# Product-key stage: first group's similarities, short lists and sums of pairs moved into the last batches of the attention in front

### What does this kernel compute?

```python
x = x + _L2_xattn_ref(_layernorm(x), ctx_1024, ...)      # stage a2
x = x + _L2_ffn_ref(_layernorm(x), ...)                  # stage f2

def _L2_ffn_ref(h, Wg, bg, Wu, bu, Wd, bd, Wq, keys, down_embed, up_embed):
    q = (h @ Wq).reshape(b, t, 2, 4, 64)
    sim = einsum('btphn,hkpn->pbthk', q, keys)           # 2 x 4 heads x 64 keys
    sc, ix = top_k(sim, 8)                               # the short lists
    all_sc = sc[0][..., :, None] + sc[1][..., None, :]   # 64 sums of pairs
    scores, pk = top_k(all_sc.reshape(b, t, 4, 64), 8)
    idx = take_along_axis(all_ix, pk)                    # experts, of 512
    w = silu(einsum('btd,bthkd->bthk', h, down_embed[idx])) * softmax(scores)
    experts = einsum('bthk,bthkd->btd', w, up_embed[idx])
    return silu(h @ Wg + bg) * (h @ Wu + bu) @ Wd + bd + experts
```

### Which lines change?

The product-key stage's statistics are in two parts (24 and 8 tiles). For its first group, normalisation, turn, similarities (now in four banks, 0, 3, 4 and 5), short lists and best lists are called from the loops of the attention in front; GpSimd starts its sums when the last scores are made. Group 1 is normalised by ScalarE in place of VectorE. The second part's Ln and Exp are put after the second tile's exponentials, its scale before the fourth tile's weighing, and one load of ScalarE's table is left out.

```diff
--- before.py
+++ after.py
@@ -172,7 +172,7 @@
         HAS_ROW = {"a1": 0, "a2": 1, "a3": 2, "f2": 3}
         LN0 = 12
         EARLY = 24
-        LN_PARTS = {"a0": ((0, LN0), (LN0, N_TILES)), "f1": ((0, EARLY), (EARLY, N_TILES)),
+        LN_PARTS = {"f2": ((0, EARLY), (EARLY, N_TILES)), "a0": ((0, LN0), (LN0, N_TILES)), "f1": ((0, EARLY), (EARLY, N_TILES)),
                     "f3": ((0, EARLY), (EARLY, N_TILES)), "a1": ((0, 16), (16, N_TILES)),
                     "a2": ((0, 20), (20, N_TILES)), "a3": ((0, 20), (20, N_TILES))}
         LN_STEPS = 10
@@ -595,6 +595,8 @@
             for b in range(B + 2):
                 if b < B:
                     ST(b)
+                if b == B - 1 and nxt.s == "f2":
+                    nxt.turn0(pe, query_taken(L, B))
                 if 1 <= b <= B:
                     PV(b - 1, 0)
                 if b + 2 < B:
@@ -607,11 +609,13 @@
                     MX(b + 2, 1)
                 if 1 <= b <= B:
                     PV(b - 1, 1)
-                if b == B and nxt.early:
+                if b == B and nxt.early and nxt.s != "f2":
                     nxt.logits0(pe)
                 if b >= 2:
                     O(b - 2)
-                if b == B - 1 and nxt.early:
+                if b == B - 1 and nxt.s == "f2":
+                    nxt.logits0(pe)
+                elif b == B - 1 and nxt.early:
                     nxt.turn0(pe, query_taken(L, B))
                 turn_ahead(b)
 
@@ -811,6 +815,8 @@
                     mx(b + 2, 1)
                 if b == 1:
                     ln_rstd_dve(dve, s, 1)
+                if b == B and nxt.s == "f2":
+                    nxt.tops0(dve)
                 if 1 <= b <= B:
                     norm(b - 1)
                 if b == B - 2 and early:
@@ -1752,12 +1758,69 @@
         WHOLE = (0,)
         FOLDS = GT + len(WHOLE)
 
+        SIM0 = (0, 3, 4, 5)
+        def f2_top(dve, G, t):
+            dve.wait_ge(S("f2_sim"), 4 * G + t + 1 + 2)
+            if t == 0 and not (isinstance(G, int) and G == 0):
+                dve.wait_ge(S("f2_mw"), 16 * G)
+            settle(dve)
+            for c in range(8):
+                dve.max(top2x[:, t, c, :] if c < 4 else top2y[:, t, c - 4, :], sim[:, t * 512 + c * 64:t * 512 + (c + 1) * 64])\
+                    .then_inc(S("f2_t1"), 1)
+            dve.wait_ge(S("f2_t1"), 32 * G + 8 * t + 8)
+            dve.tensor_tensor(pair2[:, t].rearrange("p h (a b) -> p h a b", a=8),
+                              top2x[:, t, :, :].unsqueeze(3).to_broadcast([P, NH2, 8, 8]),
+                              top2y[:, t, :, :].unsqueeze(2).to_broadcast([P, NH2, 8, 8]), ALU.add)\
+                .then_inc(S("f2_t2"), 1)
+        def f2_best(dve, G, t):
+            dve.wait_ge(S("f2_t2"), 4 * G + t + 1)
+            settle(dve)
+            for h in range(NH2):
+                dve.max(lead2[:, t, h, :], pair2[:, t, h, :]).then_inc(S("f2_t3"), 1)
+        ahead_f2 = Ahead("f2")
+        ahead_f2.norm0 = lambda dve: normalise(dve, "f2", 0, 0)
+        ahead_f2.turn0 = lambda pe, free: turn(pe, "f2", 0, 0, free)
+        def f2_sims0(pe):
+            pe.wait_ge(S("f2_simw"), 1)
+            pe.wait_ge(hs("pt"), hat("a2", "pt") + 2 * B)
+            pe.wait_ge(sem("f2", "hT"), at("f2", "hT") + 1)
+            for t in range(GT):
+                pe.matmul(bank(SIM0[t]), hT[:, 0, t * P:(t + 1) * P], simw[:, :], start=True, stop=True)\
+                    .then_inc(S("f2_sim_ps"), 1)
+        def f2_first_act(act):
+            act.sem_inc(S("f2_sim"), 2)
+            take_turned(act, "f2", 0, 0)
+            act.wait_ge(hs("kv"), hat("a2", "kv") + B)
+            for t in range(GT):
+                act.wait_ge(S("f2_sim_ps"), t + 1)
+                act.activation(sim[:, t * 512:(t + 1) * 512], bank(SIM0[t]), ACT.Copy).then_inc(S("f2_sim"), 1)
+            normalise_act(act, "f2", 1, 1)
+        def f2_tops0(dve):
+            dve.wait_ge(hs("pt"), hat("a2", "pt") + 2 * B)
+            for t in range(GT):
+                f2_top(dve, 0, t)
+        def f2_best0(dve):
+            for t in range(GT):
+                f2_best(dve, 0, t)
+        ahead_f2.logits0, ahead_f2.first_act = f2_sims0, f2_first_act
+        ahead_f2.tops0, ahead_f2.gates0 = f2_tops0, f2_best0
         def f2_pe(pe, a3):
             s = "f2"
 
-            def T(G, j, first=False):
-                if not first:
-                    pe.wait_ge(S("f2_sim"), 4 * G + 2)
+            def T(G, j):
+                pe.wait_ge(S("f2_sim"), 4 * G + 2)
                 turn(pe, s, G, j)
 
             def sims(G, j, t):
@@ -1766,10 +1829,6 @@
                 pe.matmul(bank(0), hT[:, j, t * P:(t + 1) * P], simw[:, :], start=True, stop=True)\
                     .then_inc(S("f2_sim_ps"), 1)
 
-            pe.wait_ge(S("f2_simw"), 1)
-            T(0, 0, first=True)
-            for t in range(GT):
-                sims(0, 0, t)
             T(1, 1)
             for t in range(GT):
                 sims(1, 1, t)
@@ -1866,10 +1925,8 @@
 
         def f2_act(act, a3):
             s = "f2"
-            act.sem_inc(S("f2_sim"), 2)
             act.sem_inc(S("f2_sl"), 1)
             act.sem_inc(S("f2_sg"), 1)
-            take_turned(act, s, 0, 0)
 
             def sims(G, t, before=None):
                 act.wait_ge(S("f2_sim_ps"), 4 * G + t + 1)
@@ -1910,15 +1967,15 @@
                                          scale=rstd[:, ds(4 * g + t, 1)], bias=shifted[:, ds(4 * g + t, 1)])
                 ins.then_inc(sem(s, "normed"), 1)
 
-            for t in range(GT):
-                sims(0, t)
             take_turned(act, s, 1, 1)
-            act.preload_act_table_set("natural_log_exp_and_others")
             logs(0)
             logz(0)
             for t in range(GT):
                 exps(0, t)
+                if t == 1:
+                    ln_finish_act(act, s, 1)
                 sims(1, t, 0)
+            act.wait_ge(sem(s, "ln"), at(s, "ln") + 2 * LN_STEPS)
 
             def body(g, j, one_more, two_more):
                 act.wait_ge(S("f2_pwT"), 4 * g + 1)
@@ -2010,6 +2067,8 @@
                     for t in range(1, GT):
                         pairs(G + 1, t, G)
 
+            pool.wait_ge(hs("st_ps"), hat("a2", "st_ps") + B)
             for t in range(GT):
                 pairs(0, t)
             with pool.Fori(0, N_GROUPS - 1) as g:
@@ -2022,29 +2081,12 @@
             s = "f2"
             dve.sem_inc(S("f2_aT"), 1)
             dve.sem_inc(S("f2_pwT"), 1)
-            normalise(dve, s, 0, 0)
-            normalise(dve, s, 1, 1)
 
             def top(G, t):
-
-                dve.wait_ge(S("f2_sim"), 4 * G + t + 1 + 2)
-                if t == 0 and not (isinstance(G, int) and G == 0):
-                    dve.wait_ge(S("f2_mw"), 16 * G)
-                settle(dve)
-                for c in range(8):
-                    dve.max(top2x[:, t, c, :] if c < 4 else top2y[:, t, c - 4, :], sim[:, t * 512 + c * 64:t * 512 + (c + 1) * 64])\
-                        .then_inc(S("f2_t1"), 1)
-                dve.wait_ge(S("f2_t1"), 32 * G + 8 * t + 8)
-                dve.tensor_tensor(pair2[:, t].rearrange("p h (a b) -> p h a b", a=8),
-                                  top2x[:, t, :, :].unsqueeze(3).to_broadcast([P, NH2, 8, 8]),
-                                  top2y[:, t, :, :].unsqueeze(2).to_broadcast([P, NH2, 8, 8]), ALU.add)\
-                    .then_inc(S("f2_t2"), 1)
+                f2_top(dve, G, t)
 
             def best(G, t):
-                dve.wait_ge(S("f2_t2"), 4 * G + t + 1)
-                settle(dve)
-                for h in range(NH2):
-                    dve.max(lead2[:, t, h, :], pair2[:, t, h, :]).then_inc(S("f2_t3"), 1)
+                f2_best(dve, G, t)
 
             def less_best(G):
                 dve.wait_ge(S("f2_t3"), 16 * G + 16)
@@ -2085,14 +2127,12 @@
                     .then_inc(S("f2_tt"), 1)
 
             dve.memset(tots2[:, :, NH2], -float(NH2)).then_inc(S("f2_tz"), 1)
-            for t in range(GT):
-                top(0, t)
-            for t in range(GT):
-                best(0, t)
             less_best(0)
             z(0)
             shift(0)
             for t in range(GT):
+                if t == 3:
+                    ln_rstd_dve(dve, s, 1)
                 weigh(0, t)
 
             def body(g, j, one_more, two_more):
@@ -2638,7 +2678,7 @@
                                 W["f2_keysT"][0:64, c * NK2:(c + 1) * NK2], start=True, stop=True)
             ins.then_inc(S("bvwo"), 1)
 
-        ahead = {"f1": ahead_f1, "f2": Ahead("f2"), "f3": ahead_f3}
+        ahead = {"f1": ahead_f1, "f2": ahead_f2, "f3": ahead_f3}
 
         block = ctx.enter_context(nc.Block())
 
@@ -2678,7 +2718,6 @@
             heads_dve(dve, heads["a1"], a1, ahead["f1"])
             f1_dve(dve, a2)
             heads_dve(dve, heads["a2"], a2, ahead["f2"])
-            ln_finish_dve(dve, "f2")
             f2_dve(dve, a3)
             heads_dve(dve, heads["a3"], a3, ahead["f3"])
```

(1 more changed line is left out.)

### Where does the old version spend its time?

One profiled execution on the slowest core, in us unless ns is written; L12 is line 12 of the kernel. 1 busy time (PEld: TensorE's weight loads), 2 busy tenths in 40 slices (PEclk: granted clock), 3 DMA queues, 4 the chain that ended last, 5 costly groups with the idle time before them and its releaser, 6 DMA issues. The chain is left out here.

```text
span 1215.6 us, 21191 instructions
## 1 busy us (share of the span) xinstructions
PE 964.3 (79%) x7160; PEld 640.0 (53%) x7160; DVE 837.4 (69%) x2167; ACT 643.5 (53%) x1132; POOL 462.9 (38%) x448
## 2 busy tenths in 40 slices
PE   5868810578988997899669999998889886939995
PEld 3653310554556674454326666676645573627774
DVE  4586699857885664677679999999578856314332
ACT  3424568855643454565267877775466531114442
POOL 5610000002210003345099999994111230635443
PEclk9898965779999998999859999998899978969998
DMA  7000000064000000000000000000000000223331
GB/s 276 1 1 1 1 0 0 1 196 134 2 2 1 1 1 1 1 1 2 1 0 1 2 0 0 0 0 1 1 1 2 2 1 1 93 86 91 97 82 26
DMA packets 24235, 33.78 MB, mean 28 GB/s; under 512 B 3484, under 2 KB 20389, under 8 KB 23888
## 3 DMA queue, kind: packets, MB, share of 16 engines
q1 hardware_dynamic: 20720, 26.20, 7.1%
q0 software_dynamic: 3424, 6.38, 1.5%
HBM read 18.34 MB, written 15.98 MB: 28 GB/s over the span
## 5 line engine op out<-in xcount | busy, mean ns | idle before, releaser
L785 DVE TENSOR_REDUCE hq<-psum 128x16 f32<-128x1024 f32 x96 | 114.6, 1221 | 82.0 <-PE psum L519 44.2
L1975 POOL TENSOR_TENSOR big<-big 128x512 f32<-128x512 f32 x128 | 128.6, 1044 | 19.8 <-ACT big L1880 19.8
L429 POOL TENSOR_TENSOR big<-big,w_const 128x256 f32<-128x256 f32 x48 | 36.5, 762 | 260.1 <-PE psum L565 228.3
L1903 ACT ACTIVATE psum<-big,tmp 128x512 f32<-128x512 f32 x128 | 84.9, 686 | 18.9 <-DVE big L2072 16.2
L2580 DVE SCALAR_TENSOR_TENSOR big<-psum,big 128x128 f32<-128x128 f32 x118 | 36.1, 348 | 85.5 <-issue 65.7
L2072 DVE SCALAR_TENSOR_TENSOR big<-big,tmp,psum 128x512 f32<-128x512 f32 x128 | 90.5, 744 | 5.5 <-ACT psum L1903 2.5
L675 ACT ACTIVATE big<-psum 128x1024 f32<-128x1024 f32 x64 | 62.0, 1021 | 54.5 <-PE psum L549 54.5
L790 DVE RECIPROCAL big<-psum 128x256 f32<-128x256 f32 x48 | 84.0, 1751 | 6.1 <-PE psum L565 5.9
L2282 POOL DMA_INDIRECT out<-big x59 | 58.0, 982 | 69.5 <-DVE big L2590 36.9
L1985 POOL TENSOR_TENSOR big<-big 128x1024 f32<-128x1024 f32 x32 | 75.3, 2364 | 11.6 <-DVE big L2072 11.6
L1443 PE MATMUL psum<-f_downT,tmp 128*128 128x128 f32 x192 | 24.9, 293 | 68.0 <-DVE tmp L1326 68.0
(11 more groups left out here) (311 smaller groups left out, 2640.3 us busy)
## 6 DMA issues: line engine op xcount, KB each, us to landing
rows<-pad SPq DMA_DIRECT2D x1, 7670.0 KB, 34.1
big<-rows SPq DMA_DIRECT2D x59, 130.0 KB
tmp<-in_pack_f SPq DMA_DIRECT2D x1, 2051.0 KB, 9.7
w_f<-in_pack_f SPq DMA_DIRECT2D x1, 1280.0 KB, 12.5
tmp<-in_pack_once SPq DMA_DIRECT2D x1, 960.0 KB, 7.1
out<-big POOLq DMA_INDIRECT x59
X<-in_x SPq DMA_DIRECT2D x1, 768.0 KB, 5.2
w_a<-in_pack_a SPq DMA_DIRECT2D x3, 256.0 KB, 8.0
```

Of the source, the lines that this page charges most:

```text
L785: dve.tensor_reduce(nm, psum[:, 1 + 2 * t:3 + 2 * t, :].rearrange("p c (r l k) -> p (c r) l k", r=2, k=SK), AX.X, ALU.max, negate=True).th ...
L1903: act.activation(bank(EX_BANK + h % 2), ssum[t][:, h * 512:(h + 1) * 512], ACT.Exp, bias=shift2[:, t * NH2 + h:t * NH2 + h + 1]).then_inc( ...
L1975: ins = pool.tensor_tensor(ssum[t][:, h * 512:(h + 1) * 512].rearrange("p (i j) -> p i j", i=ROWS2), st[:, 0, h, 0:ROWS2].unsqueeze(2).to_ ...
```

### How fast was the old version?

| | |
|---|---|
| median of 3 runs | 1217.52 us (1216.44 to 1219.08) |
| the profiled execution | 1217.4 us, span 1215.6 us |
| mean granted TensorE clock | 0.898 |
| busy over the span | PE 964.3 us (79%), DVE 837.4 (69%), ACT 643.5 (53%), POOL 462.9 (38%) |
| 593 to 598 us | PE busy 3.06 of 5.00, DVE 3.49, ACT 0, POOL 0, clock 1.00 |
| 598 to 603 us | PE 0 of 5.00, DVE 3.85, ACT 0.46, POOL 0, clock 0.65 |
| 603 to 608 us | PE 3.22 of 5.00, DVE 1.27, ACT 1.19, POOL 0.13, clock 0.50 |
| 608 to 614 us | PE 4.44 of 6.00, DVE 3.44, ACT 1.19, POOL 6.00, clock 0.50 |
| 614 to 620 us | PE 4.63 of 6.00, DVE 4.69, ACT 2.48, POOL 6.00, clock 0.50 |
| 620 to 626 us | PE 1.07 of 6.00, DVE 4.03, ACT 4.88, POOL 5.77, clock 0.50 |

### What was expected?

GpSimd was taken to bound the product-key stage. VectorE's chain summed to a first weighing 9.5 us earlier, less perhaps 0.3 for a new wait and ScalarE's small operations; predicted 1208.4 us, range 1205.5 to 1212.5.

### What happened to the run time?

The edit hardly moved the run time (-0.43%).

| | before | after |
|---|---|---|
| median of 20 runs | 1219.12 us (1212.98 to 1223.53) | 1213.57 us (1207.71 to 1220.27) |
| ratio, 95% interval | | 0.9957 (0.9939 to 0.9975) |
| the profiled execution | 1217.4 us, span 1215.6 us | 1215.35 us, span 1213.6 us |
| mean granted TensorE clock | 0.898 | 0.895 |

What follows compares the result with a forecast made beforehand.

Steps and rivals of the forecast that it cites:

- GpSimd sets the stage's pace, and the change is worth what it brings forward the first fold: Product-key stage: GpSimd needs some 28 us per group of four tiles; its first fold had waited for VectorE's weighing until 625.34.
- The turn of group 0 adds 3.0 to batch 14: Attention's tail: group 0's scale, normalisation and turn (0.7) ahead of batch 14's product move its reciprocal from 590.41 to 593.4.
- Short lists 6.6, the rest of the chain as in the rows: VectorE after batch 14's reciprocal: normalisation 2.2, residual and statistics 1.6, lists with pair sums 6.6, batch 15 2.2, best lists 2.1.
- the sum: VectorE's chain added up from 590.41 to the first weighing: 612.8 against 622.32, 9.5 us earlier.
- Variance 0.8: VectorE's chain ahead of the first weighing: variance takes 0.8 us, after residual 1.6 and before logarithm steps and first exponential 2.3.
- out of the way: GpSimd starts near 596 and ends its 16 sums near 612, after which VectorE's chain decides.
- The second part's scale, 1.2 us, meets GpSimd in its folds and costs little: At tile 3 of the product-key stage: scale of 1.2 us while GpSimd is still in its folds, so little cost.
- the way to the other side: Attention's tail: TensorE waits for group 0's rows, clock halves, tail grows over 10 us, 1220 us; chance of slower 0.03.

Runs made afterwards that it cites:

- the second trace of before: The kernel before, unchanged, run again for another trace: 1220.80 us, batch 13's reciprocal at 583.62, distances behind it 1.56 us longer.

### Why the prediction fell short

The main cause: the change puts VectorE's small operations on the second part's statistics (8 tiles) beside GpSimd's sums of pairs, and there they are held. With the ten operations left out the kernel took 0.9886 of the time before, with the same ten moved into a stretch in which GpSimd idles 0.9876 (0.9851 to 0.9900), against 0.9957 (0.9939 to 0.9975) with them where the change puts them: some 9 to 10 us of 1219 hang on where ten operations of 0.2 us stand. This is not a matter of which clock an execution got: with the ten moved, five executions with a mean clock of 0.904 to 0.908 have a median of 1201.86 us, with them where the change puts them the ten at 0.903 to 0.908 have 1210.08.

The holds are not the only thing that could have closed the gap to the forecast. With the ten left in place and only the first group's turn (TensorE's transposes of its normalised rows) put back behind batch 14's products, the kernel took 0.9908 (0.9882 to 0.9935), some 6 us less than with the change as it is. But the turn's delay stood in the forecast at about its size, and the holds did not stand in it at all.

Point by point, each step of the prediction in short form (a plus sign counts in us from the start of batch 13's reciprocal, the last large VectorE instruction ahead of the change):

- "GpSimd sets the stage's pace, and the change is worth what it brings forward the first fold." Right wherever VectorE kept up: from the first fold to the second group's there were 28.66 us before, 28.41 with the operations moved, 28.43 with only the scale moved. In the kernel after it was 34.68, since GpSimd waited 0.76 and 5.18 us for VectorE.
- "The turn of group 0 adds 3.0 to batch 14." It was 2.5 where the clock stayed at full speed (reciprocal at +6.82 against +4.36), 3.8 in the profiled execution, whose clock fell to 0.61 while TensorE waited for the rows. The price was about right, for what it delays by itself. Putting the turn back brought the first fold 3.1 us forward and cut GpSimd's waits inside the first group from 5.94 us to 2.94, 6 us together, as much as the times show. Why those waits shrank with it was not tested.
- "Short lists 6.6, the rest of the chain as in the rows." The lists took 5.94 (595.85 to 601.79). With the turn 0.8 us longer than forecast and the lists 0.7 shorter, the variance began at +23.64, where the sum had +23.65 (609.7 less 586.05). That this comes out so exactly is luck: the two misses cancel.
- "Variance 0.8", on VectorE, with GpSimd "out of the way". This is the first step that failed. From the first of the six operations to the first one of the next step it took 4.35 us (607.69 to 612.04), with four of them at 0.85 to 1.29. The first weighing came at +30.25, where the sum had +26.75 (612.8 less 586.05), and those 3.5 us are all of the difference. The trace before had these operations at the old seam, 0.18 to 0.21 us each with GpSimd idle; moving GpSimd's sums forward was the very change. By the forecast's own figures the two overlap: it had the variance from 609.7 to 610.5 and the end of GpSimd's sums near 612.
- "The second part's scale, 1.2 us, meets GpSimd in its folds and costs little." This is the second. It took 4.2 us (624.05 to 628.23) and met not the folds but the next group's sums behind them (622.91 to 626.95) and the addition after those. It made ScalarE wait 3.97, and GpSimd was the engine that waited in the end. With the turn put back, the same hold cost GpSimd 2.94 us, with the clock at 1.00 from 628 on; in the profiled execution of the kernel after it was 5.94, with TensorE at 0.52 and 0.63 from 632 to 640. The other 3 us go along with the clock; no run changed the clock alone, so this share is read from two traces and not shown. In the times the scale's place counts for less: with only the scale moved, executions at the higher clock took as long as those of the kernel after (1210.19 against 1210.08), those at the lower clock 3 us less (1214.87 against 1217.80).
- The clock was named as the way to the other side, in the tail. There it cost about 1.3 us in the traced execution (3.8 against 2.5). The larger fall came later, in the first group's multiplication, where it was back at 1.00 only from 640 on, as in the kernel before; with the ten operations moved it was back from 624 on. Executions differ: 1217.80 us is the median of nine at 0.893 to 0.896, 1210.08 that of ten at 0.903 and more. So half of the executions gain nearly what was forecast and half little; the clock alone was not varied, and why an execution falls on one side was not traced.

The Trainium skill has the mechanism, in "SBUF — State Buffer", section "SBUF: two separate sides": the port pair that VectorE and GpSimd share is "an exclusive lock, not a bandwidth split", taken for the whole instruction by whichever starts first, and on VectorE's side only operations with two SBUF inputs (beside a GpSimd operation that reads SBUF) or in a two-port mode need it. The traces agree in who is held: the variance's L224 to L228 and the scale's L243 to L249 read SBUF twice, while the MAX8 of the short lists (four in 0.60 us) and the additions with one PSUM operand (0.42 us, as with GpSimd idle) ran through beside the same sums. L230, with one SBUF input, was held 1.30 us beside GpSimd's bias in the kernel with the turn put back; that agrees only if it ran in a two-port mode, which no trace shows. In how long they are held, the rule and the measurement differ, and the measurement decides: by the rule a held operation gets in at the end of the instruction under way, as it did in the kernel after, but with the sums made in instructions of 0.57 us one waited 6.36 us, for all that remained. In the trace before, too, one operation of 0.2 us took 4.16 at 820.84.

What stays open: with all ten moved, the ratio speaks for some 15 us (12 to 18) against the kernel before, more than the 9.5 that the sum had for the change without any hold. The traces show 9.75 at the end of the stage's last fold (+245.94 against +255.69; 11.1 against the second trace of before). From there to the end the traces scatter between 369 and 378 us from kernel to kernel, so the rest could not be assigned. How much belongs to the variance and how much to the scale is open as well. Moving the scale alone brought 0.9944 (0.9925 to 0.9963), though its trace, of an execution at the higher clock, had the second group's first fold 6.3 us earlier than the trace of the kernel after, at the lower one. The times lay more on the variance (at the higher clock 1210.19 us with only the scale moved, 1201.86 with both), but the variance alone was never moved.

### What carries over to other kernels?

When work is moved so that GpSimd runs where it used to idle, go through every VectorE operation that will now stand beside it: one that reads SBUF twice costs, however few its columns, its own time plus at least the rest of the GpSimd instruction under way (0.85 to 1.29 us here), at worst the rest of GpSimd's back-to-back series (6.36 us here). Put such operations into a gap of GpSimd; here one was some 3 us further down the same code. Operations with one operand in PSUM were not held here; giving the small ones such an operand was not tried. And look in the trace before for a short operation with one long outlier: it names the hold in advance.

### What did the runs show of the hardware?

- A VectorE operation on 8 columns took 0.85 to 1.29 us beside GpSimd's instructions of 1.00 to 1.25 us and ended with one of them, 0.16 us with GpSimd idle.
- With GpSimd's instructions at 0.57 us, one operation was held for 6.36 us over all that remained; with 1.00 us instructions it got through at the next boundary in three kernels, but in the kernel before, at 820.84, it was held 4.16 us over several. In the one trace with shorter instructions on GpSimd, they did not let VectorE in sooner.
- GpSimd itself was not slowed by any of this: 16 sums took 16.02 us before and 16.03 after.
- TensorE, busy 2.01 of 4.00 us in a stretch with a mean grant of 0.91, was granted 0.52 in the next 4 us.
